# A batch of 32 tiles in two parts of 20 and 12 instead of 16 and 16, with the second part's shared experts placed between scatters

**Profiler page.** The page is one execution under the profiler, slowest core; times in us unless marked ns, Lnnn a source line. Parts: engine busy times, 40 slices in busy tenths (PEclk is TensorE's granted clock), DMA queues, the critical chain, the costliest instruction groups (busy, mean ns, idle before and its releaser), DMA issues.

```text
span 1360.0 us, 20958 instructions
## 1 busy us (share of the span) xinstructions
PE 1143.4 (84%) x6232; PEld 776.8 (57%) x6232; DVE 844.2 (62%) x2982; ACT 675.6 (50%) x1192; POOL 532.8 (39%) x544
## 2 busy tenths in 40 slices
PE   6999989768888878777787866798888799888998
PEld 3566656335555555476776756787775344334443
DVE  6888876976676647843333323556655766787653
ACT  4556654435554534334444433454545565656776
POOL 0000000326666620436666626564553666662000
PEclk9999999869999979879999977998989899989999
DMA  9996000001111140045555534554554425452242
GB/s 302 294 290 225 0 0 1 1 8 44 43 44 44 42 107 0 10 123 168 178 173 164 181 125 120 156 168 147 165 159 178 144 81 179 169 174 86 81 167 106
DMA packets 104391, 164.89 MB, mean 121 GB/s; under 512 B 13423, under 2 KB 63063, under 8 KB 99673
## 3 DMA queue, kind: packets, MB, share of 16 engines
q1 hardware_dynamic: 87806, 130.39, 29.3%
q0 software_dynamic: 16512, 33.59, 8.3%
HBM read 94.46 MB, written 69.47 MB: 121 GB/s over the span
## 4 chain that ended last, share of the span: by engine, by line
PE 62%; DVE 17%; issue 6%; another core or an unknown queue 6%; ACT 6%; POOL 2%; DMA 0%; DVEq 0%; SPq 0%; ACTq 0%
PE PS L1829 6%; PE PS L694 6%; PE PS L704 6%; PE PS L1846 5%; PE PS L1661 5%; PE PS L1671 4%; PE PS L1635 4%; PE PS L1654 4%; PE PS L1640 3%; PE PS L1823 3%; PE PS L1838 3%; PE PS L1716 2%; PE PS L1723 2%; DVE sb_A L1566 2%
## 5 line engine op out<-in xcount | busy, mean ns | idle before, releaser
L958 POOL DMA_INDIRECT sb_Y<-sorted_out,sb_POS x256 | 252.6, 987 | 196.9 <-issue 66.5
L939 POOL DMA_INDIRECT sorted_rows<-sb_XR,sb_POS x256 | 246.1, 961 | 153.8 <-issue 63.3
L1829 PE MATMUL PS<-sb_WGU,sb_A 128*128 x768 | 152.9, 347 | 33.8 <-issue 30.4
L1562 DVE TENSOR_SCALAR sb_A<-PS 128x4 f32<-128x4 f32 x96 | 15.5, 162 | 236.3 <-ACT sb_A L1125 127.2
L1829 PEld LDWEIGHTS PS<-sb_WGU,sb_A 128*128 128x128 f32 x768 | 131.0, 211 | 44.3 <-issue 44.0
L704 PE MATMUL PS<-sb_A,sb_RT 128*128 128x512 f32 x256 | 134.9, 611 | 12.4 <-DVE sb_A L524 9.5
L1120 ACT ACTIVATE sb_A<-PS 128x512 f32<-128x512 f32 x96 | 57.2, 596 | 163.7 <-PE PS L1823 99.9
L899 POOL TENSOR_TENSOR sb_A<-sb_A 88x512 f32<-88x512 f32 x16 | 21.2, 1343 | 298.3 <-ACT sb_A L1078 298.3
L1846 PE MATMUL PS<-sb_RW,sb_A 88*128 x768 | 113.5, 294 | 28.6 <-issue 14.4
L524 DVE SCALAR_TENSOR_TENSOR sb_A<-sb_A,sb_RW 128x512 f32<-128x512 f32 x124 | 84.9, 691 | 84.6 <-ACT sb_A L374 65.4
L368 ACT ACTIVATE sb_A<-PS,sb_A 128x512 f32<-128x512 f32 x128 | 87.6, 684 | 86.7 <-PE PS L694 66.5
(11 more groups left out here) (274 smaller groups left out, 2080.6 us busy)
## 6 DMA issues: line engine op xcount, KB each, us to landing
sb_RW<-routing SPq DMA_DIRECT2D x31, 1024.0 KB
sorted_rows<-sb_RT SPq DMA_DIRECT2D x2, 12288.0 KB, 76.9
sb_A<-sorted_rows SPq DMA_DIRECT2D x96, 256.0 KB
sorted_out<-sb_A SPq DMA_DIRECT2D x96, 256.0 KB
sb_WGU<-in_wgu SPq DMA_DIRECT2D x1, 5664.0 KB, 61.3
sorted_rows<-sb_XR,sb_POS POOLq DMA_INDIRECT x256
sb_Y<-sorted_out,sb_POS POOLq DMA_INDIRECT x256
sb_RW<-in_wd SPq DMA_DIRECT2D x1, 2816.0 KB
```

Of the source, the lines that this page charges most:

```text
L939: pool.indirect_dma_start(out=xs[c], in_=XR[:, t, :], in_offset=None, out_offset=bass.IndirectOffsetOnAxis(ap=POS[:, b * TOPK + k:b * TOPK ...
L958: pool.indirect_dma_start(out=GBUF[r][:, k * D:(k + 1) * D], out_offset=None, in_=ys[c], in_offset=bass.IndirectOffsetOnAxis(ap=POS[:, b * ...
L1829: ins = mm(gu_bank[r % 2][:, t, 0:1 + 2 * EI], EXT[:, t * P:(t + 1) * P], WGU[:, e[t], :], start=True, stop=True)
```

**Old kernel.**

- median of 3 runs: 1365.74 us (1362.16 to 1366.49)
- profiled execution: 1361.82 us, span 1360.0 us
- TensorE matmul busy: 1143.4 us (84%)
- VectorE / ScalarE / GpSimd busy: 844.2 / 675.6 / 532.8 us
- scatter, 256 indirect DMAs: 246.1 us busy on GpSimd
- gather, 256 indirect DMAs: 252.6 us busy on GpSimd
- chain that ended last: PE 62%, DVE 17%, issue 6%, unknown queue 6%, ACT 6%

**Task.**

```python
x = x + tanh(g_xattn[0]) * L0_xattn(layernorm(x), ctx)   # 16-head linear attention, then an MLP of 512
x = x + tanh(g_ffn[0])   * L0_ffn(layernorm(x))
x = x + tanh(g_xattn[1]) * L1_xattn(layernorm(x), ctx)   # sigmoid attention
x = x + tanh(g_ffn[1])   * L1_ffn(layernorm(x))          # 16 experts, 4 chosen, computed densely

# L0_ffn: 64 experts of width 88, 8 chosen per token out of 4 of 8 groups, and a shared expert of width 176
rw     = route(x, gate_w, gate_bias)
routed = sum over e of rw[:, e] * (silu(x @ Wg[e].T) * (x @ Wu[e].T)) @ Wd[e].T
shared = (silu(x @ Sg.T) * (x @ Su.T)) @ Sd.T
return routed + shared
```

**Change tried.** The parts have 20 and 12 tiles. Expert slots are 224 and 160 (192 each before), steps 56 and 40 (48 each before). The scatter of part 0 is cut: 12 tiles are paced by the second attention, three by the second MLP, and five stand around the three groups of the second part's shared experts, paced by routing events. The scatter of part 1 has 12 tiles, paced by two scatters a step of the first experts (three before). The gather of 32 tiles is divided anew: 15 tiles paced by the second experts, the others by layer 2. Row additions are 13 beside the second experts and 19 in layer 2 (16 and 16 before). The early layer 2 work inside the second experts starts at other steps; the statistics and scaling of group 1 move to the start of layer 2. Buffers of the routing and of the shared experts are laid out anew.

```diff
-TC = B // CHUNKS
-GC = TC // G
-SLOTS = TC * P * TOPK // P + E
-SS = SLOTS // G
+TILES = (20, 12)
+GROUPS = [t // G for t in TILES]
+FIRST = (0, TILES[0])
+FIRSTG = (0, GROUPS[0])
+SLOTS = [t * P * TOPK // P + E for t in TILES]
+STEPS = [s // G for s in SLOTS]
...
-        EARLY_A, EARLY_R, EARLY_Z = (13, 33), 26, (12, 27, 38)
+        EARLY_A = ((13, 14, 15, 16, 17, 19, 21), (28, 29, 30, 32, 33, 35, 37))
+        EARLY_R, EARLY_Z = (25, 26, 31), (12, 25, 36)
...
+                stats(slots(1), True)
                 z2(1)
-                adds_at = [8 + 9 * t // 2 for t in range(TC)]
+                affine(1)
+                done = STEPS[1] // 3
+                adds_at = [1 + 4 * t for t in range(B - done)]
...
             for c in range(CHUNKS):
-                o = c * SS
+                o, SS = STEP0[c], STEPS[c]
+                sp.wait_ge(p_first, 16 * TOPK * TILES[1])
                 for i in range(2):
-                    sp.wait_ge(p_sc[i], 16 * TOPK * (TC // 2) * (c + 1))
+                    sp.wait_ge(p_sc[i], 16 * TOPK * (FIRST[c] + TILES[c] - TILES[1]) // 2)
...
-            def shared(c):
-                for g in range(c * GC, (c + 1) * GC):
-                    sil, h = SIL[g % 2], SHH[g % 2]
-                    for n in range(2):
-                        pool.wait_ge(r_si, g * 2 + (n + 1))
-                        nc.gpsimd.tensor_tensor(h[:, n, :], sil[:, n, :], h[:, n, :], ALU.mult).then_inc(r_h, 1)
-                    pool.wait_ge(r_oe, g + 1)
-                    xg = X[:, g * G:(g + 1) * G, :]
-                    nc.gpsimd.tensor_tensor(xg, SHO[g % 2].rearrange("p (t d) -> p t d", t=G), xg, ALU.add).then_inc(r_x, 1)
+            def shared(g):
+                sil, h = SIL[g % 2], SHH[g % 2]
+                for n in range(2):
+                    pool.wait_ge(r_si, g * 2 + (n + 1))
+                    nc.gpsimd.tensor_tensor(h[:, n, :], sil[:, n, :], h[:, n, :], ALU.mult).then_inc(r_h, 1)
+                pool.wait_ge(r_oe, g + 1)
+                xg = X[:, g * G:(g + 1) * G, :]
+                nc.gpsimd.tensor_tensor(xg, SHO[g % 2].rearrange("p (t d) -> p t d", t=G), xg, ALU.add).then_inc(r_x, 1)
...
+            def mlp_pace(g, k):
+                if k == 0:
+                    pool.wait_ge(m_t, g + 1)
+                if k == 1 and g > FIRSTG[1]:
+                    pool.wait_ge(m_o, g)
+                if k in (2, 3, 5, 6):
+                    pool.wait_ge(m_h, g * 4 + (2, 3, 5, 6).index(k) + 1)
+
+            def route_pace(n):
+                g, r = FIRSTG[1], RANKED[1]
+                events = {2: (r_o, g + 1), 4: (r_gu, 2 * g + 5), 6: (r_gu, 2 * g + 6), 12: (t_rank, r + 1),
+                          14: (t_rank, r + 2), 20: (t_rank, r + 3), 24: (t_rank, r + 4)}
+                if n in events:
+                    pool.wait_ge(*events[n])
...
-                        if c == 0:
-                            attention_pace(b + TC, k)
+                        n = t * TOPK + k
+                        if c:
+                            expert_pace(0, 1 + n // 2, n % 2 * 2)
+                        elif t < TILES[1]:
+                            attention_pace(TILES[0] + t, k)
+                        elif t < TILES[1] + GROUPS[1]:
+                            mlp_pace(FIRSTG[1] + t - TILES[1], k)
                         else:
-                            expert_pace(0, t * TOPK + k)
+                            route_pace(n - (TILES[1] + GROUPS[1]) * TOPK)
...
-            for c in range(CHUNKS):
-                shared(c)
-                scatter(c)
+            for g in range(GROUPS[0]):
+                shared(g)
+            done = 0
+            for g in range(FIRSTG[1], B // G):
+                upto = TILES[1] + 3 + g - FIRSTG[1]
+                scatter(0, done, upto)
+                shared(g)
+                done = upto
+            scatter(0, done, TILES[0])
+            scatter(1, 0, TILES[1])
             for c in range(CHUNKS):
                 gather(c)
```

More of the change, by code:

```diff
@@ L47 @@
 CHUNKS = 2
-TC = B // CHUNKS
 G = 4
-GC = TC // G
-SLOTS = TC * P * TOPK // P + E
-SS = SLOTS // G
+TILES = (20, 12)
+GROUPS = [t // G for t in TILES]
+TM = max(TILES)
+GM = TM // G
+FIRST = (0, TILES[0])
+FIRSTG = (0, GROUPS[0])
+SLOTS = [t * P * TOPK // P + E for t in TILES]
+SLOT0 = (0, SLOTS[0])
+ALL_SLOTS = sum(SLOTS)
+STEPS = [s // G for s in SLOTS]
+STEP0 = (0, STEPS[0])
+ALL_STEPS = sum(STEPS)
+RG = 4
+RT = RG * G
 BIG = 65536.0
@@ L160, in build @@
         TMP = A1[:, 2560:3072]
[L161 to L166, removed]
+        XT4 = [A1[:, 512 * i:512 * (i + 1)] for i in range(GM)]
+        SIL = [A1[0:EI, 2560 + 1024 * i:3584 + 1024 * i].rearrange("p (c n) -> p c n", c=2) for i in range(2)]
+        SHH = [A1[0:EI, 4608 + 1024 * i:5632 + 1024 * i].rearrange("p (c n) -> p c n", c=2) for i in range(2)]
+        SHO = [Yf[:, 512 * i:512 * (i + 1)] for i in range(2)]
+        RS, RC, RA, RB, RK = (RT5[:, i:j] for i, j in (
+            (0, 1280), (1280, 1792), (1792, 3072), (3072, 4096), (4096, 5120)))
         XB = [A1[:, 512 * i:512 * (i + 1)].rearrange("p (t n) -> p t n", t=G) for i in range(4)]
@@ L197, in build @@
         RTF = LB[0:E1, 4096:6144]
-        GL, GO = (LB[:, 7168 + 320 * i:7488 + 320 * i].rearrange("p (t e) -> p t e", t=TC) for i in range(2))
-        GM8 = LB[:, 7808:7936].rearrange("p (t e) -> p t e", t=TC)
+        GL, GO = (LB[:, 7168 + 320 * i:7488 + 320 * i].rearrange("p (t e) -> p t e", t=RT) for i in range(2))
+        GM8 = LB[:, 7808:7936].rearrange("p (t e) -> p t e", t=RT)
         GD, GSA, GSB, GSEL = (LB[:, 7936 + 256 * i:8192 + 256 * i] for i in range(4))
-        GSUM = LB[:, 9856:9856 + TC]
+        GSUM = LB[:, 9856:9856 + RT]
         TT0, ZB0 = AW[:, 3072:3584], AW[:, 3584:4096]
@@ L232, in build @@
             "sigmoid", "chosen", "ranks", "ranks_out", "slots", "slots_dram", "slots_row", "rows"))
-        NRK = GC + 1
-        p_sc = [sem(f"scatter{i}") for i in range(2)]
+        RANKED = (0, GROUPS[0] + 1, sum(GROUPS) + 2)
+        CHOSEN = (0, (GROUPS[0] + 1) // 2)
+        p_first, p_sc = sem("scatter_first_tiles"), [sem(f"scatter{i}") for i in range(2)]
         e_ld = [sem(f"ex_load{i}") for i in range(4)]
@@ L461, in x @@
                 dve.wait_ge(n_x, a + 1)
-                bn(X, BS, ([a % GC * G + t for t in range(G)], [a * G + t for t in range(G)]))
+                bn(X, BS, ([a % RG * G + t for t in range(G)], [a * G + t for t in range(G)]))
             def z2(a):
                 for t in range(G):
-                    i = a % GC * G + t
+                    i = a % RG * G + t
                     ins = v.tensor_scalar(t3(zb(a))[:, t, :], X[:, a * G + t, :], mean[:, one(i)],
@@ L863, in _ @@
                             sp.dma_start(dst[:, part, :], a[name][:, part, :]).then_inc(ld_l, 16)
-                    if c and q in (5, 10):
-                        next_context(q // 5)
-                    if c and q == 9:
+                    if c and q in (4, 8):
+                        next_context(q // 4)
+                    if c and q == 8:
                         routing_to_dram(0)
-                    if c and q == 10:
-                        routing(0, 0)
                 for i in range(SS - 7, SS):
                     store(i, i)
-            for part in range(1, 3):
+            for part in range(3):
                 routing(0, part)
@@ L941, in scatter @@
                             out_offset=bass.IndirectOffsetOnAxis(ap=POS[:, b * TOPK + k:b * TOPK + k + 1], axis=0),
-                        ).then_inc(p_sc[t % 2], 16)
+                        ).then_inc(p_first if c == 0 and t < TILES[1] else p_sc[t % 2], 16)
             def gather(c):
@@ L1097, in route @@
                 scores(2)
-                z_out(3)
-                scores(3)
+                if n > 3:
+                    z_out(3)
+                    scores(3)
                 silus(0)
+                if n > 4:
+                    z_out(4)
+                    scores(4)
                 silus(1)
@@ L1104, in route @@
                 out(1)
-                silus(3)
-                out(2)
+                if n > 3:
+                    silus(3)
+                    out(2)
                 ranks(0)
                 ranks(1)
-                out(3)
-                ranks(2)
-                ranks(3)
-                act.wait_ge(t_rank, (c + 1) * NRK)
+                if n > 4:
+                    silus(4)
+                out(3 if n > 3 else 2)
+                for i in range(2, min(n, 4)):
+                    ranks(i)
+                if n > 4:
+                    out(4)
+                    ranks(4)
+                act.wait_ge(t_rank, RANKED[c + 1])
                 nc.scalar.activation(NT[:, 1, :], bank(7)[:, 0:E], ACT.Copy).then_inc(t_rout, 1)
             def experts(c):
-                o = c * SS
+                o, SS = STEP0[c], STEPS[c]
                 def x_out(i):
@@ L1320, in attention, with body @@
                 next_z(lo + 1)
```

(133 more changed lines are left out.)

250 lines of the change are left out of this document (121 added, 129 removed).

**Forecast.** GpSimd's scatter order between the second attention and the first expert step was taken to set the time. 14 + 25 - 6, less something for the unseen, gave about 26 us slower: 1392 us, range 1366 to 1412.

**Outcome.** Change in run time: +3.4%.

The changed kernel took 1409.14 us (median of 10 runs, 1402.17 to 1414.65), the kernel before 1361.13 us in the same comparison: a ratio of 1.0336, with an interval of 1.0298 to 1.0375. It is slower by 48 us. The profiled execution took 1405.51 us.

What follows compares the result with a forecast made beforehand.

Steps and rivals of the forecast that it cites:

- Slower, by GpSimd's sequence ahead of the experts: Before the first expert step: loads wait for every first-part scatter, issued in GpSimd's order; about 26 us slower, chance 0.80.
- case for a faster kernel: Scatters hide entirely behind second MLP and routing, leaving only relief and shorter second routing; about 1352 us, chance 0.15.
- The second attention ends 14 us later: Fifth first-MLP group and third first-routing selection round add 20 us; four attention tiles moved away from scatters gain 6 us.
- 18 to 33 us more between the last scatter of the second attention and the first expert step: That stretch takes 105 to 120 us against 87, with 64 scatters (81 us) and three shared groups (16 to 24 us).
- the wait for the first silu: GpSimd, after the second attention, also idles while waiting for the first silu; no size of its own.
- 6 us given back by 32 fewer scatters in the first experts: Beside the first expert steps, 32 fewer scatters at the attention's 0.2 us each give back about 6 us.
- A few us for three more row additions in layer 2: Layer 2 gets three more row additions, costing a few us.
- 39 us for the later start: Start of the first experts: 14 us from the second attention's later end plus 25 us from the stretch after it.
- another 7 us for what it could not see: Whole kernel: something taken off the sum 14 + 25 - 6 for unseen effects, leaving about 26 us slower.

Runs made afterwards that it cites:

- the kernel with 40 scatters through the second MLP and routing: Changed kernel with the scatters of tiles 15 and 16 moved ahead of the first shared group, into GpSimd's 20 us silu wait; ratio 1.0262 to the kernel before.

**Why the prediction was right, and which terms were mis-sized.**

The main cause: in GpSimd's order 64 scatters of the first part now come behind the second attention, around and behind the second part's shared experts, and the first expert step may load no row before the last of them has landed. The last scatter ended at 639.3 us where GpSimd had been done at 575.6, the first expert transpose moved from 578.5 to 645.7 us, and the whole from 1361.1 to 1409.1 us. With 40 of these scatters left out the first transpose came 57 us earlier, 4.5 us behind the last rank count (TensorE's last product of the routing), and the kernel took 0.987 of the time before instead of 1.034.

- **Slower, by GpSimd's sequence ahead of the experts: right.** The prediction had 1392 us with a range of 1366 to 1412; the measured 1409 us lies at its upper end. The forecast of some 26 us was too small, since the measured difference is 48 us. Its case for a faster kernel, that the scatters hide entirely behind the second MLP and routing, did not come: 40 of the 64, 52 us of GpSimd, stood behind the first shared product and came on top. The 24 beside the second MLP were not free either. TensorE took 36.2 us for its three groups (508.7 to 544.9) and 36.7 us for four before, where a group in the steady run takes 8.1 us, and ScalarE waited 8.5 us there with no releaser shown. That these scatters cost some 8 us is an estimate from that comparison; no run left them out.
- **The second attention ends 14 us later: right.** Its last eight output products started at 488.4 us before and at 505.1 us after, 16.7 us. A tile costs 10.3 us without scatters and 11.95 us beside them in the kernel after, as in the one before.
- **18 to 33 us more between the last scatter of the second attention and the first expert step: too small.** The stretch went from 87 to 137 us, 50 us more. From 508.3 to 639.3 us GpSimd spent 81 us on 64 scatters and 24 us on three groups of shared work, as forecast. The step that was mis-sized is the idle time: the prediction put some 100 us of work and 5 to 20 us for everything else, and named the wait for the first silu without a size of its own. That wait was 20 us, others and some longer scatters took some 6 us, and another 6 us lie between the last scatter and the first transpose, for landing and loading. The kernel before could have given most of it: GpSimd waited 51.8 us there for the first silu, and with one MLP group less (8.1 us) and 24 scatters at 1.26 us in that time (30 us) some 13 us are left.
- **The profile's end of a scatter is not its landing.** The last scatter ends at 639.3 us, the loads, which wait for its landing, go out at 640.7, and the first transpose stands at 645.7: 1.4 us at most for the landing and 4.9 us for the load. The Trainium skill (Perfetto Trace Analysis, DMA Instruction — SWDGE (GPSIMD)) says that for such a DMA the profiler reports the end of making the descriptors and not that of moving the data; the 1.4 us here agree with it.
- **6 us given back by 32 fewer scatters in the first experts: far too small.** The first experts went from 228.3 to 190.1 us with eight steps more. The prediction counted the scatters that went away and took the price of one from the attention, 0.2 us, as if it were fixed; the new pace, two a step instead of three, had no term. The price is not fixed: a step takes 4.53 us with three scatters and 3.14 us with two. With the changed kernel's 96 scatters put back to three a step, a step took 4.68 us while they ran and 3.06 us behind them, the first experts took 234.4 us, and the kernel 1.062 of the time before instead of 1.034. Three scatters at a pitch of 1.26 us (3.8 us) are longer than a step of 3.1 us, and two (2.5 us) are shorter. That this is the reason is argued: GpSimd did pause between the scatters in the long steps too, and what made ScalarE and VectorE wait there is not known.
- **A few us for three more row additions in layer 2: too small.** Layer 2 went from 323.1 to 339.5 us. TensorE's timeline at the first expert product of layer 2 and its waits for VectorE, before:

```profile
1044.67 1.13 PE L704 MATMUL PS<-sb_A,sb_RT 128*128 128x512 f32 x2
...
PE PS L704 <- DVE sb_A L524: 9.5, 7, 2.4
```

  And after, with the window behind the 4.5 us wait (busy us and instructions of each engine, granted clock, DMA share, GB/s):

```profile
1072.90 1.92 PE L649 MATMUL PS<-sb_A,sb_RT 128*32 128x512 f32 x2 [4.50 <-ACT sb_A L329]
...
1079.78 2.08 PE L722 MATMUL PS<-sb_A,sb_RT 128*128 128x512 f32 x2
...
1072.90:1086.00 13.10, 13.10 (x21) 4.58 (x22) 4.96 (x13) 5.86 (x10) 7.74 (x8) 0.52 0.69 248
...
PE PS L722 <- DVE sb_A L537: 16.7, 8, 5.5
```

  The last line of each is TensorE's wait for VectorE's weighting in the whole of layer 2 (us in total, times, longest). From the last product of the experts to the first expert product it is 15.6 us after and 7.7 us before. TensorE waits 4.5 us for a copy of ScalarE, and in the 13 us behind that wait its granted clock was 0.52, the lower level of 1.2 GHz, so that a pair of products takes 2.08 instead of 1.13 us. The whole of layer 2 has 10.6 us more of such idle time on TensorE (39.6 against 29.0 us) and 5.9 us more of busy time. The waits for the weighting grew by 7.2 us, those for another VectorE instruction (L505 before, L518 after) fell by 4.6. No run isolated these parts; that they come from the moved statistics and the denser row additions is not shown. VectorE's statistics and scaling, now at the start of the stream, ended at 1068.1 us, and the copy that TensorE waited for started at 1072.3.
- **The interleaving of shared experts and scatters is not what costs.** With the three groups put in front of all five late tiles the last rank count came 23 us earlier, the first expert step 2.7 us, and the time was 1.031 of that before, within the interval of the change. With two of the tiles moved into the 20 us gap in front of the groups the first step came 9.5 us earlier, not 20: the first silu was then 13 us late.

The balance: 16.7 us and 50 us for the later start, 38 us back in the first experts, 2 us in the second, 16.4 us lost in layer 2, together 43.7 us in the spans. The prediction had 39 us for the later start, 6 us back, nothing in the sum for layer 2 and no term for the second experts, and it took off another 7 us for what it could not see. So 28 us of the start and 16 us of layer 2 were missing, and 32 us that the first experts gave back: the mechanism of the start was right, but that the total lay in the range is in part luck, errors in opposite directions.

**What to carry to other kernels.**

When work of an in-order engine is cut and put between other work, add up that engine's whole queue up to the event that a later stage waits for, with the waits for its partners in it: the stage starts when the queue ends, in whatever order it stands. Price scatters issued beside a stage by how many fall to one step of it: what counted here was two or three a step, 2.5 or 3.8 us of GpSimd against a step of 3.1 us, and not how many scatters there were in all. A change may contain a gain larger than its loss in another stage; a balance of stage starts, before and after, shows both in one table.

**What the runs showed of the hardware.**

While GpSimd issued runs of indirect DMAs at its full pitch of 1.26 us, waits on other engines ended late with no event in the trace that explains it. In the expert steps with three scatters these were single waits of up to 4.9 us. In the kernel with 40 scatters through the second MLP and routing, 23 of them in a row without a pause, a ScalarE instruction started 16.4 us after the TensorE products that it waits for had ended, and TensorE's transposes started 3.8 us after the VectorE instructions that they wait for. With two scatters a step, where GpSimd paused for 0.6 us (0.9 instead of 0.3 us of idle time) behind every second one, such waits of ScalarE and VectorE came to 2.3 us in 135 us. Whether the pauses make the difference is open, since with three a step GpSimd paused as well, only less regularly, and the mean pitch was nearly the same (1.51 us with three a step in the kernel before, 1.57 us with two).

The Trainium skill (SBUF — State Buffer, Who interferes with whom) names the port pair that VectorE and GpSimd share as the only point where engines get in each other's way in SBUF, and says that TensorE and ScalarE never wait there. That lock alone does not explain these runs, since ScalarE waited 11.5 us for nothing but TensorE products that had already ended. What is held up, and where, stays open.
